# Two softmax attentions with 32-row score matmuls, a mask outside TensorE, and PV two slots back

### What does this kernel compute?

```python
# layer 2
q, kk, v = (qkv[0], qkv[1], qkv[2])
scores = jnp.einsum('bhnd,bhmd->bhnm', q, kk) * scale
A = jax.nn.softmax(scores, axis=-1)
out = jnp.einsum('bhnm,bhmd->bhnd', A, v)
# layer 3
k = _ln((x @ Wk.T).reshape(b, t, h, s), kln_w, kln_b)
q = _ln((x @ Wq.T).reshape(b, t, h, s), qln_w, qln_b)
v = (x @ Wv.T).reshape(b, t, h, s)
dot = jnp.einsum('bqhs,bkhs->bhqk', q, k) * scalefactor
dot = jnp.where(jnp.triu(jnp.ones((t, t), dtype=bool), k=1), -jnp.inf, dot)
out = jnp.einsum('bhqk,bkhs->bqhs', jax.nn.softmax(dot, axis=-1), v)
```

### What was edited?

- `k_one`, its zeroing and its DMAs are gone. Scores and maxima multiply 32 rows of `k_st` and `q_st`/`q_less` straight, head h in rows 32h to 32h+31.
- Maxima come in pairs of heads (2, 3) and (0, 1): two matmuls into two banks of one tile, and one semaphore. The ring of maxima has 2 pairs (4 banks), the ring of scores 2 banks instead of 4.
- A slot's order on TensorE is: maxima of heads 2, 3; scores 0, 1; maxima of heads 0, 1; scores 2, 3; then PV of two slots before (one slot before, in the middle of the slot, until now).
- Layer 2: one reduce reads a pair (two 512-wide banks). Layer 3: no mask matmul. VectorE adds the mask and takes the maximum with one `tensor_tensor_reduce` for each head, written back into PSUM; GpSimd zeroes the masked part of the diagonal block of the exponentials, one `affine_select` over 4 heads for each slot, and PV waits for it.
- Layer 3: the mean over each head is taken out of the weights once, instead of out of q and k in each batch; GpSimd's work for each batch moves into the slots.

```diff
@@ attention, TensorE
             def maximum(ub, ug, n):
-                last = pe.matmul(bank[:, 0:keys(qt)], q_st[ug][:, qt * P:(qt + 1) * P], k_one[ug][:, h, 0:keys(qt)],
-                                 start=True, stop=not causal)
-                if causal:
-                    last = pe.matmul(bank[:, qt * P:(qt + 1) * P], ident16[:, :], after_q[:, :], start=False, stop=True)
+                for i, h in enumerate((h0, h1)):
+                    last = pe.matmul(bank[:, i, 0:keys(qt)], q_st[ug][32 * h:32 * h + 32, qt * P:(qt + 1) * P],
+                                     k_st[ug][32 * h:32 * h + 32, 0:keys(qt)], start=True, stop=True)
                 last.then_inc(best.full, 1)
...
             def scores(b, par, g, kt, h):
-                last = pe.matmul(bank[:, rows(kt)], k_one[g][:, h, kt * P:(kt + 1) * P], q_less[g % 2][:, rows(kt)],
-                                 start=True, stop=not causal)
-                if causal:
-                    last = pe.matmul(bank[:, kt * P:(kt + 1) * P], ident16[:, :], after_k[:, :], start=False, stop=True)
-                last.then_inc(score.full, 1)
+                pe.matmul(bank[:, rows(kt)], k_st[g][32 * h:32 * h + 32, kt * P:(kt + 1) * P],
+                          q_less[g % 2][32 * h:32 * h + 32, rows(kt)], start=True, stop=True).then_inc(score.full, 1)
...
             def values(b, par, g, kt):
+                if causal:
+                    pe.wait_ge(past_only, (b * G + g) * T + (kt + 1))
...
-                        score_and_maximum(0)
-                        score_and_maximum(1)
+                        if unit:
+                            maximum(*unit[0])
+                        scores(b, par, g, kt, 0)
+                        scores(b, par, g, kt, 1)
...
+                        if unit:
+                            maximum(*unit[1])
+                        scores(b, par, g, kt, 2)
+                        scores(b, par, g, kt, 3)
+                        if finished := valued(kind, b, par, g, kt):
+                            values(*finished)
@@ attention, banks
-        best = Ring(sem, "best", bank[0:2], UNITS)
-        score = Ring(sem, "score", bank[2:6], G * T * H4)
+        best = Ring(sem, "best", [best_scores[:, 0:2, :], best_scores[:, 2:4, :]], PAIRS)
+        score = Ring(sem, "score", bank[0:2], G * T * H4)
@@ attention, GpSimd
+            def keep_past(b, par, g, kt):
+
+                n = (g * T + kt) * H4
+                diagonal = probs[kt][:, :, kt * P:(kt + 1) * P]
+                pool.wait_ge(score.free, score.drained(b, n + H4 - 1))
+                pool.sem_inc(probs_seen, 1)
+                pool.affine_select(out=diagonal, in_=diagonal, compare_op=ALU.is_ge, fill=0.0, base=0,
+                                   pattern=[[0, H4], [1, P]], channel_multiplier=-1).then_inc(past_only, 1)
@@ attention, VectorE
-                dve.tensor_reduce(maxima[ug % 2][:, qt, row:row + 1], bank[:, 0:keys(qt)], AX_X, ALU.max, negate=True)\
-                   .then_inc(best.free, 1)
+                if causal:
+                    dve.sem_inc(pair_seen, 1)
+                    for i, h in enumerate((h0, h1)):
+                        last = dve.tensor_tensor_reduce(
+                            bank[:, i, 0:keys(qt)], bank[:, i, 0:keys(qt)], after_q[:, N - keys(qt):N], 1.0, MASKED,
+                            ALU.add, ALU.max, maxima[ug % 2][:, qt, h, ROW_MAX:ROW_MAX + 1])
+                else:
+                    last = dve.tensor_reduce(maxima[ug % 2][:, qt, h0:h1 + 1, ROW_MAX], bank, AX_X, ALU.max)
+                last.then_inc(best.free, 1)
```

More of the change, by code:

```diff
@@ L1000, in attention @@
     G, H4 = 4, 4
[L1001 to L1002 removed]
+    PAIRS = T * H4 // 2
+    HALF = PAIRS // 2
+    LAG = 2
     ROW_MAX = 3 * HD
@@ L1021, in part @@
         for g in range(G):
+            late = more or later(g, 3)[0] == 0
             for kt in range(T):
[L1023 to L1032, removed]
+                whole = [JOB_AT[g, kt]] if more and (g, kt) in JOB_AT else []
+                if kt == 0:
+                    names += whole + ([("QS", g)] if late else [])
+                if kt == 1 and late:
+                    names.append(("KS", g))
+                if kt == LAG and not (kind == "first" and g == 0):
+                    names.append(("OT", g))
+                if kt == LAG + 1 and (more or later(g, 1)[0] == 0):
                     names.append(("MT", g))
+                if kt == 3:
+                    names += whole
         return names
@@ L1051, in attention @@
         q_less = pair("q_less", [P, N], F32R)
-        k_one = [sb(f"k_one{g}", [P, H4, N], F32R) for g in range(G)]
-        maxima = pair("maxima", [P, T, P])
-        probs = [sb(f"probs{i}", [P, N]) for i in range(2 * H4)]
+        maxima = pair("maxima", [P, T, H4, 32])
+        probs = [sb(f"probs{i}", [P, H4, N]) for i in range(T)]
         oT, r_sum = sb("oT", [P, N]), sb("r_sum", [P, T, H4])
@@ L1064, in attention @@
+            after_q = sb("after_q", [P, N])
         else:
             w_qk = pair("w_qk", [P, P])
-        bank = banks(8)
-        best = Ring(sem, "best", bank[0:2], UNITS)
-        score = Ring(sem, "score", bank[2:6], G * T * H4)
[L1069 to L1073, removed]
+        best_scores = ctx.enter_context(nc.psum_tensor(f"a{layer}_best_scores", [P, 4, N], F32))
@@ new lines, in attention @@
+        bank = banks(4)
+        best = Ring(sem, "best", [best_scores[:, 0:2, :], best_scores[:, 2:4, :]], PAIRS)
+        score = Ring(sem, "score", bank[0:2], G * T * H4)
+        pv = bank[2]
+        misc = Misc(sem, "misc", bank[3], pv, lists, (("QS", 0), ("MT", 0), ("QS", 2)))
+        pv_round, pv_free, hi_ready, k_ones_ready, select_zero, select_ready, v_zero, v_ones, dve_setup, dve_own = (
+            sem(n) for n in ("pv_round", "pv_free", "hi_ready", "k_ones_ready", "select_zero", "select_ready",
@@ L1106, in units, with heads_of @@
                 return []
-            first = (HALF, HALF + H4, 0, H4)[kt]
-            return [(b + db, ug, n) for n in range(first, first + H4)]
+            first = (HALF, HALF + 2, 0, 2)[kt]
+            return [(b + db, ug, n) for n in (first, first + 1)]
+        def heads_of(n):
+            return (QUERY_TILES[n // 2],) + ((2, 3) if n % 2 == 0 else (0, 1))
         def stacked(kind, b, g):
@@ L1115, in unit_count, with valued, square_heads @@
         def unit_count(b, g):
-            return (b * G + g) * UNITS
-        def groups(t):
-            return t[:, :, :, :].rearrange("p t h d -> p (t h) d")
+            return (b * G + g) * PAIRS
+        def valued(kind, b, par, g, kt):
+            g, kt, back = (g, kt - LAG, 0) if kt >= LAG else ((g - 1) % G, kt - LAG + T, int(g == 0))
+            return None if kind == "first" and back else (b - back, 1 - par if back else par, g, kt)
         def flat(t):
             return t[:, :, :, :].rearrange("p t h d -> p t (h d)")
[L1125 to L1129, removed]
+        def square_heads(eng, nb):
             eng.tensor_tensor(flat(sq), flat(qk), flat(qk), ALU.mult).then_inc(sq_ready, 1)
         def scale_heads(eng, chain, nb):
+            groups = qk[:, :, :, :].rearrange("p t h d -> p (t h) d")
             of_head = st_rstd[:, :].unsqueeze(2).broadcast_to([P, T * 2 * HEADS, HD])
             tokens = lambda t: t[:, :, :].rearrange("p h d -> p (h d)").unsqueeze(1).broadcast_to([P, T, 2 * HEADS * HD])
+            chain.begin(nb)
             eng.wait_ge(rstd_ready, nb + 1)
-            chain.link(eng.tensor_tensor(groups(qk), groups(qk), of_head, ALU.mult))
+            chain.link(eng.tensor_tensor(groups, groups, of_head, ALU.mult))
             chain.link(eng.tensor_tensor(flat(qk), flat(qk), tokens(w_tile), ALU.mult))
@@ L1232, in values @@
                     pe.wait_ge(pv_free, b * G + (g + 1))
+                if causal:
+                    pe.wait_ge(past_only, (b * G + g) * T + (kt + 1))
+                pe.wait_ge(score.free, score.drained(b, n + H4 - 1))
                 for h in range(H4):
-                    pe.wait_ge(score.free, score.drained(b, n + h))
                     last = pe.matmul(pv[32 * h:32 * h + 32, rows(kt)], vaug[par][:, kt, H4 * g + h, :],
-                                     probs[(kt % 2) * H4 + h][:, rows(kt)], start=(kt == 0), stop=(kt == T - 1),
+                                     probs[kt][:, h, rows(kt)], start=(kt == 0), stop=(kt == T - 1),
                                      skip_group_check=True)
@@ L1261, in ahead @@
                     stack("ahead", 0, "KS", g, 0, g)
[L1262 to L1265, removed]
+                pe.wait_ge(misc.free, misc.turn("ahead", 0, "KS", 0) + 1)
+                for n in range(PAIRS):
                     maximum(0, 0, n)
-                    if n == H4:
+                    if n == 2:
                         turn_x("ahead", 0, 1, 1, 1)
@@ L1307, in body @@
+                        scores(b, par, g, kt, 1)
+                        if kt == 0:
```

(70 more changed lines are left out.)

117 lines of the change are left out of this document (55 added, 62 removed).

### What did one profiled run look like?

The page is one execution under the profiler, slowest core; times in us unless marked ns, Lnnn a source line. Parts: engine busy times, 40 slices in busy tenths (PEclk is TensorE's granted clock), DMA queues, the critical chain, the costliest instruction groups (busy, mean ns, idle before and its releaser), DMA issues. The chain is left out here.

```text
span 2662.4 us, 47394 instructions
## 1 busy us (share of the span) xinstructions
PE 2446.2 (92%) x14808; PEld 1752.0 (66%) x14808; DVE 1805.2 (68%) x4539; ACT 1405.1 (53%) x2519; POOL 384.1 (14%) x357
## 2 busy tenths in 40 slices
PE   5888788769999999899999999999996899999988
PEld 3444355435555555599999989999996566666657
DVE  5778878877777777565656655665657666666656
ACT  2444322216666676555655555565554466666654
POOL 1111243330000000011011000110002111111211
PEclk8999899879999999899999999999998799999999
DMA  3000000000000000200000010000000000000001
GB/s 80 0 0 0 1 0 0 0 12 17 19 19 16 17 16 16 64 1 0 16 17 0 0 33 1 0 0 1 0 0 0 20 17 21 18 17 18 21 5 32
DMA packets 28631, 34.41 MB, mean 13 GB/s; under 512 B 6065, under 2 KB 14910, under 8 KB 28478
## 3 DMA queue, kind: packets, MB, share of 16 engines
q1 hardware_dynamic: 24426, 29.18, 4.2%
q10 hardware_dynamic: 4052, 3.39, 0.5%
HBM read 13.67 MB, written 2.10 MB: 6 GB/s over the span
## 5 line engine op out<-in xcount | busy, mean ns | idle before, releaser
L1590 DVE TENSOR_REDUCE a_maxima<-a_bank 128x1 f32<-128x512 f32 (+3 forms) x1024 | 573.0, 586 | 257.5 <-PE a_bank L1207 143.4
L1413 ACT ACTIVATE a_probs<-a_bank 128x512 f32<-128x512 f32 (+3 forms) x1024 | 498.2, 521 | 278.9 <-PE a_bank L1221 137.8
L1790 PE MATMUL moe_bank<-moe_w,moe_hT 128*128 128x128 f32 x4096 | 475.5, 276 | 0.0
L1790 PEld LDWEIGHTS moe_bank<-moe_w,moe_hT 128*128 128x128 f32 x4096 | 467.3, 192 | 2.5
L1842 ACT ACTIVATE moe_hT<-moe_bank,moe_b 128x512 f32<-128x512 f32 x512 | 349.6, 689 | 225.8 <-PE moe_bank L1781 222.3
L1221 PE MATMUL a_bank<-a_q_less,a_k_one 128*128 128x512 f32 (+3 forms) x1024 | 428.0, 422 | 7.9 <-issue 4.7
L1204 PE MATMUL a_bank<-a_k_one,a_q_st 128*128 128x512 f32 (+3 forms) x1024 | 421.1, 414 | 13.1 <-DVE a_maxima L1590 6.0
L1221 PEld LDWEIGHTS a_bank<-a_q_less,a_k_one 128*128 128x128 f32 x1024 | 196.7, 193 | 189.8 <-ACT a_probs L1413 141.1
L1966 DVE SCALAR_TENSOR_TENSOR all_xm<-moe_bank,moe_cw,all_xm 128x128 f32 x512 | 143.9, 343 | 210.9 <-PE moe_bank L1790 210.9
L128 POOL TENSOR_TENSOR all_ln_rstd<-all_ln_var,all_minus_half 128x4 f32<-128x4 f32 x75 | 77.4, 1032 | 1201.7 <-DVE all_ln_var L117 1200.3
L1204 PEld LDWEIGHTS a_bank<-a_k_one,a_q_st 128*128 128x128 f32 x1024 | 204.2, 200 | 67.6 <-DVE a_maxima L1590 49.5
(11 more groups left out here) (307 smaller groups left out, 3662.7 us busy)
## 6 DMA issues: line engine op xcount, KB each, us to landing
a_k_one<-a_k_st SPq DMA_DIRECT2D x256, 64.0 KB, 2.0
moe_w<-L_ffn_w SPq DMA_DIRECT2D x4, 1024.0 KB, 5.3
out<-all_x SPq DMA_DIRECT2D x8, 256.0 KB, 2.3
load_raw<-L_ffn_We SPq DMA_DIRECT2D x1, 512.0 KB
all_w<-L_ffn_w ACTq DMA_DIRECT2D x2, 256.0 KB
all_w_hidden<-L_attn_W_hidden ACTq DMA_DIRECT2D x1, 256.0 KB
load_raw<-L_attn_qkv_w SPq DMA_DIRECT2D x1, 192.0 KB
load_raw<-L_attn_W_qkv SPq DMA_DIRECT2D x1, 192.0 KB
```

What stands on the lines that cost most here:

```text
L1413: act.activation(probs[(kt % 2) * H4 + h][:, rows(kt)], bank[:, rows(kt)], ACT.Exp, scale=SCALE)\
L1590: dve.tensor_reduce(maxima[ug % 2][:, qt, row:row + 1], bank[:, 0:keys(qt)], AX_X, ALU.max, negate=True)\
L1790: last = pe.matmul(bank[:, t * P:(t + 1) * P], hT[e % 2][:, f, t * P:(t + 1) * P], w2[wpar][:, e, f, :], start=(f == 0), stop=(f == F - 1))
```

### How long did it take before?

| what | before |
|---|---|
| measured time, median of 3 | 2661.74 us |
| profiled execution, its span | 2662.4 us |
| TensorE busy, whole span | 2446.2 us (92%) |
| VectorE busy, whole span | 1805.2 us (68%) |
| ScalarE busy, whole span | 1405.1 us (53%) |
| row-maximum reduces (L1590), 1024 | 573.0 us, 586 ns each |
| exponentials (L1413), 1024 | 498.2 us, 521 ns each |
| mask matmuls (L1207 and L1224), 512 each | 119.8 and 118.3 us |
| PV matmuls (L1235), 2048 | 237.3 us |

### What did the forecast say?

TensorE was taken to bound both attentions, the limit then passing to VectorE and ScalarE. Layer 2 was to lose 45 us and layer 3 96 us, shorter prologue included, giving 2520 us, range 2440 to 2605.

### What happened to the run time?

New time over old: 1.123, so slower.

The changed kernel takes 2994.19 us (median of 4 runs, 2970.26 to 2999.25) against 2662.19 us: ratio 1.123, 95% interval 1.119 to 1.127, so 332 us slower. The profiled executions span 2997.5 and 2662.4 us.

What follows compares the result with a forecast made beforehand.

Steps and rivals of the forecast that it cites:

- the three engines run nearly in step: Both attentions: ScalarE, VectorE and TensorE wait on each other; 3.75 us a slot in layer 2, 3.2 in layer 3.
- The slots of before: Baseline slot times in the attentions: 4.10 us in layer 2 (525 / 128), 3.95 in layer 3 (505 / 128).
- TensorE needs some 2.5 us a slot: Both attentions: TensorE falls from 3.9 and 3.8 us a slot; the limit passes to VectorE and ScalarE.
- the 8 score and maximum matmuls overlap in four row groups: TensorE, each slot: these matmuls overlap as the PV matmuls do, costing about 0.6 us instead of 1.8.
- VectorE gains by pairs in layer 2 and keeps its load in layer 3: VectorE: a pair costs 1.22 us instead of 1.38, leaving 2.8 us a slot; layer 3 keeps 2.5 to 2.7.
- two score banks hold ScalarE back a little: Each exponential, 1.09 us for two, waits on a matmul issued only when the one two before it ended.
- The way to the slower side: Layer 3: masked reduce takes twice a plain one, 4.6 us a slot, kernel about 2700 us; chance of slower 0.09.

### Why was the prediction wrong?

The forecast was 2520 us (2440 to 2605), 142 us faster; the kernel takes 2994 us, 332 us slower.

**The main cause.** The change moves PV from one to two slots behind the exponentials, and with it everything that hangs on PV. Put back to one slot, by one constant, the kernel takes 2755 to 2811 us (four executions, median 2787) instead of 2994: 207 of the 332 us by the medians, 232 by the two shorter ones. With the 128-row matmuls also put back in layer 3 it takes 2682 us, 80 to 105 less again. The two costs work on each other through TensorE's clock. These are times from an attention's first exponential to its last, with the mean granted clock:

| | PV two slots back | PV one slot back | before the change |
|---|---|---|---|
| layer 2, 32-row matmuls | 686 us, 0.67 | 525 and 529 us, 0.95 and 0.94 | |
| layer 2, 128-row matmuls | 590 us, 1.00 | 539 us, 1.00 | 490 us, 1.00 |
| layer 3, 32-row matmuls | 639 us, 0.57 | 614 and 578 us, 0.55 and 0.63 | |
| layer 3, 128-row matmuls | not tried | 476 us, 0.95 | 483 us, 0.99 |

At full clock the second slot of lag costs 51 us in layer 2; with 32-row matmuls it costs 157 to 161, and the clock falls from 0.95 to 0.67 with it. TensorE is busy for 84% of the layer in both, so its idle share does not tell why, and that stays open. The shares depend on the order in which the two are undone: in layer 2 the 128-row matmuls alone give back 96 us, the lag alone 161, both together 147. With PV one slot back the 32-row matmuls are 10 to 14 us faster than 128-row ones in layer 2, where the clock nearly holds, and 102 us slower in layer 3, where it does not (578 against 476; 138 in the longer execution).

**Step: the three engines run nearly in step, 3.75 us a slot in layer 2 and 3.2 in layer 3, with the second slot of lag at no cost.** This step failed. A slot takes 5.36 and 4.99 us (685.9 and 638.7 over 128). The prediction counted each engine's work and the distance from the last score to the next slot's first, but did not follow what the lag carries with it. Copying PV's result out, turning and normalising it, turning the maxima and subtracting them from q run in one fixed order, and the turned results share one PSUM bank. They slid a slot later, so that all of it from the normalising on falls into a group's last slot, and the next group's scores wait for its end. It could be read from the whole diff: the jobs that turn the output, turn the maxima and subtract them moved from `kt == 1` and `kt == 2` to `kt == LAG` and `kt == LAG + 1`, with LAG 2, and TensorE's wait for the subtraction at the start of a group stayed. In the traces with 128-row matmuls in layer 2 the turning of the maxima waited for the normalising 30 times in 32 groups, 43.5 us in all; with PV one slot back it never did.

The forecast of a gain failed apart from this, too. The slots of before were taken as 4.10 and 3.95 us, from windows with the attentions' prologues in them; from exponential to exponential they are 3.83 and 3.77. With PV one slot back and the clock at 0.95 a slot still takes 4.10 us in layer 2, and with the 128-row matmuls 3.72 in layer 3. The 2 score banks alone cost the old kernel 22 us. The new order within a slot and the paired maxima are left for the rest; neither was tried alone.

**Step: TensorE needs some 2.5 us a slot.** This failed as well. By the prediction's own terms the sum is 2.7 in layer 2 (3.9 less 1.2). It took its durations from stretches at a clock of 0.96 to 1.00 and kept that clock. TensorE's busy time came to 573 us in layer 2, 4.5 us a slot, at a clock of 0.67. With 128-row matmuls put back in that layer the clock was 1.00, at nearly the same share of busy time (85% against 84%). With PV one slot back and 32-row matmuls, at 0.95, it was still busy for 3.5 us a slot (443.6 over 128); how much of that is the tails of overlapping matmuls is not known. The prediction did not name the clock at all, and no part of its range came from it.

**Step: the 8 score and maximum matmuls overlap in four row groups and cost about 0.6 us instead of 1.8.** This held for the matmuls themselves. With PV one slot back, at full clock, the timeline has four 512-wide tiles 0.34 us ahead of the next, so some 0.68 us for eight:

```profile
703.12 0.50 PE L1210 MATMUL a_best_scores<-a_k_st,a_q_st 32*128 32x512 f32 x2
...
703.12 0.49 PE L1226 MATMUL a_bank<-a_q_less,a_k_st 32*128 32x512 f32 x2
...
703.46 0.39 PE L1210 MATMUL a_best_scores<-a_k_st,a_q_st 32*128 32x512 f32 x2
```

Against four matmuls 0.23 us apart (0.92 us) that is a gain of 2.7 times. The Trainium skill, "TensorE: Matmul & The Clock Gate", Part 3, gives 3.07 times for four 32-row matmuls of 512 columns; the trace comes near it.

**Step: VectorE gains by pairs in layer 2 and keeps its load in layer 3.** The price of a pair was right: 1223 ns where 1.22 us were forecast. The gain was under half: VectorE's busy time in layer 2 went from 366.7 to 350.1 us, 0.13 us a slot where 0.3 were forecast. The plain reduces of before had cost less of it than their 0.68 us each, as some overlap: 487 recorded ones kept it busy for 313.1 us, 0.64 us each. In layer 3 it kept its load, 312.0 and 311.9 us. The gain bought nothing, as VectorE was idle for half of the time.

**Step: two score banks hold ScalarE back a little.** About right: 2 banks alone cost the old kernel 22 us in all.

**The way to the slower side** was named as a masked reduce of twice the time, 2700 us. That reduce takes 718 ns instead of 688 for 512 keys. The kernel came out slower than even that, by two costs that the prediction did not have: the lag's chain and the clock.

### What carries over to other kernels?

When a stage is moved a slot later, follow what depends on it up to where the next group begins; here one constant turned slack into a chain through three engines, and the kernel is some 200 us slower by it. Before replacing zero-padded matmuls by ones of fewer rows, ask what the clock and the neighbours will do. Between 128-row matmuls each 32-row one waits until the last is nearly over (0.73 us at half clock), and in layer 3 what was saved on the array was lost to a clock of 0.55 to 0.63. Read the granted clock beside TensorE's busy share; 95% busy at 0.50 was 36 matmuls in 10 us, 77% busy at 1.00 was 48.

### What did the runs show of the hardware?

- A change of tiling makes the next weights wait. Between a 128-row and a 32-row matmul of 512 columns the next weight load began 0.72 to 0.73 us after the start of the last matmul, at half clock, after 0.44 us of idle time; between two 128-row matmuls, also at half clock, it began after 0.17 us. 32-row matmuls in different row groups started within 0.01 us of each other. The Trainium skill, "TensorEngine Tiling (Array Packing)", Key Properties, says it in a line: "Mode switching requires drain". The traces agree. At half clock, with a mask matmul of 128 columns after each 32-row tile, it cost some 0.22 us a tile, by an estimate that doubles the 0.36 us which tile and mask took at full clock.
- A busy TensorE does not keep its clock. With only the score and maximum matmuls of the old kernel cut to 32 rows, layer 3 had TensorE busy for 1085 of 1085 us at a granted clock of 0.51, and layer 2 for 97% of 551 us at 0.82. With 128-row matmuls layer 2 had 1.00, at 98% busy in the old kernel and at 85% in the new order with PV two slots back. The Trainium skill, "TensorE: Matmul & The Clock Gate", "Why this matters for your kernels", advises to keep TensorE busy without gaps so that it gets and keeps the full clock. By these runs busy time as the profile counts it is not enough; here the kind of matmul decided. Whether the clock follows the rows in use or the changes between tilings stays open: 1024 more matmuls at full depth, each between two changes of tiling, left the clock at 0.54 in layer 3.
- The same program of layer 3 (32-row matmuls, PV one slot back) took 614 us at a mean clock of 0.55 in one kernel and 578 us at 0.63 in another. Kernels whose clock switched often also scattered more: four executions of the changed kernel spread over 29 us and of the one with PV one slot back over 57, those of the kernel before over 5. Why is not shown.
